# Windowed cross-attention on one core: tiles handled in pairs, one-hot rows from a matmul, squares from a rectified copy

### What does this kernel compute?

```python
def rmsnorm(x, gamma):
    return x * lax.rsqrt(jnp.mean(x * x, axis=-1, keepdims=True) + EPS_RMS) * gamma
q = split(rmsnorm(x_tokens, gamma_q) @ Wq.T)
kn = rmsnorm(ctx, gamma_kv)
k, v = split(kn @ Wk.T), split(kn @ Wv.T)
mask = (jnp.abs(ctx_pos - ctx_index_per_token[:, :, None]) <= 1)[:, None]
scores = jnp.einsum('bhqd,bhkd->bhqk', q, k) / math.sqrt(hd)
w = jnp.where(mask, jnp.square(jax.nn.relu(scores)), 0.0)
denom = jnp.maximum(w.sum(-1, keepdims=True), EPS_DEN)
out = jnp.einsum('bhqk,bhkd->bhqd', w / denom, v)
return x_tokens + merge(out) @ Wo.T
```

### What does the change do?

The path for near indices becomes a program of its own, fully unrolled, with constant waits. Its unit is a pair of tiles: column splits, query projection and copy, score reduction, weighing, transposes, splits, output projection, copy and residual take two tiles in one instruction or one hand-over. The products with the keys and the copies of the values stay per tile. Output work follows two pairs later. The one-hot matrix of a batch comes from one matmul with a two-row contraction, whose result ScalarE turns into zeros and ones; the indices of all batches are loaded once, into two rows per batch. ScalarE writes a rectified copy of the scores to PSUM, and VectorE multiplies it with the scores; sums and reciprocals also go to PSUM.

```diff
-                nc.scalar.activation(far[:, :], idx_pairs[:, pair, :], ACT.Abs, bias=minus_row[:, :]).then_inc(far_ready, 1)
...
-                nc.scalar.activation(onehot[:, i:i + 2, :].rearrange("p i t -> p (i t)"), far[:, :], ACT.Relu,
-                                     bias=1.0, scale=-1.0).then_inc(onehot_ready, 2)
...
-                sp.dma_start(idx_bc[:, b, :], idx_cols[b].partition_broadcast(P)).then_inc(idx_loaded, 16)
...
+            for n in range(2):
+                sp.dma_start(spread_i32[n:P:32, :, :],
+                             idx_cols.rearrange("(h q) s -> q h s", h=2)).then_inc(spread_here, 16)
...
+                def make_onehot(b):
+                    bank = v_ps[:, 1, :] if b == 0 else kv_ps[:, :]
+                    act.wait_ge(spread_done, b + 1)
+                    if b >= 2:
+                        act.wait_ge(tile_v, TPB * (b - 1))
+                    nc.scalar.activation(onehot_near[:, b % 2, :], bank, ACT.Relu, bias=one_less[:, :]).then_inc(onehot_made, 1)
...
+                def rectify(g):
+                    act.wait_ge(scored, g + 1)
+                    if g + 1 < NP:
+                        act.wait_ge(pair_q, g + 2)
+                    nc.scalar.activation(rect_ps, score[:, g % 2, :], ACT.Relu).then_inc(rectified, 1)
...
-                    nc.vector.scalar_tensor_tensor(w_raw[:, :, :], score[:, both, :], 0.0, score[:, both, :],
-                                                   ALU.max, ALU.mult).then_inc(squared_ready, 1)
...
+                def square(g):
+                    dve.wait_ge(rectified, g + 1)
+                    nc.vector.tensor_tensor(w_raw[:, :], rect_ps, score[:, g % 2, :], ALU.mult).then_inc(squared, 1)
...
+                def product(g, s):
+                    dve.wait_ge(pair_q, g + 1)
+                    dve.wait_ge(tile_k, 2 * g + s + 1)
+                    nc.vector.tensor_tensor(
+                        prod[:, s, :].rearrange("p (j d) -> p j d", j=WIN),
+                        k_win[:, 0:WIN * D].rearrange("p (j d) -> p j d", j=WIN),
+                        q_sb[:, g % 2, s * D:(s + 1) * D].unsqueeze(1).to_broadcast([P, WIN, D]),
+                        ALU.mult).then_inc(tile_prod, 1)
...
+                def reduce(g):
+                    dve.wait_ge(tile_prod, 2 * g + 2)
+                    nc.vector.tensor_reduce(score[:, g % 2, :],
+                                            prod[:, :, :].rearrange("p s n -> p (s n)").rearrange("p (a d) -> p a d", d=HD),
+                                            AX.X, ALU.add).then_inc(scored, 1)
...
+                for g in range(NP):
...
+                    if u is not None:
+                        kv_low(u, u)
+                        if u + 1 < B:
+                            context_low(u + 1, u + 1)
+                    if g >= 1:
+                        square(g - 1)
...
+                        sums(g - 1)
...
+                    product(g, 0)
...
+                    if g >= 1:
+                        bound(g - 1)
...
+                        invert(g - 1)
...
+                        normalize(g - 1)
+                    product(g, 1)
...
+                    if g >= 2:
+                        attention_low(g - 2)
+                    reduce(g)
...
+                def spread(b):
+                    h, q = b // 4, b % 4
...
+                    bank = v_ps[:, 1, :] if b == 0 else kv_ps[:, :]
+                    nc.tensor.matmul(bank, spread_st[32 * q:32 * q + 2, :], spread_mv[32 * q:32 * q + 2, h, :],
+                                     start=True, stop=True).then_inc(spread_done, 1)
...
+                for g in range(NP):
+                    keys(g, 0)
+                    values(g, 0)
...
+                    if g >= 2:
+                        transpose_sum(g - 2)
+                    keys(g, 1)
+                    values(g, 1)
+                    if g % 2 == 1 and g // 2 + 1 < B:
+                        spread(g // 2 + 1)
+                    if g + 1 < NP:
+                        query(g + 1)
...
+                    if u is not None:
+                        kv_project(u)
+                    if g >= 2:
+                        project_out(g - 2)
```

More of the change, by code:

```diff
@@ L30 @@
 NT = B * TPB
+NP = NT // 2
 WIN = 3
@@ L44 @@
 PARTS = ((0, 0), (1, 0), (0, 1))
[L47 to L69, removed]
+BLOCKS = list(range(-1, NBLK - 1))
 def is_first(n):
@@ L110, in over_batches, with made_in @@
         body(b)
+def made_in(g):
+    b = {0: 1, 1: 2}.get(g, g // 2 + 2 if g % 2 == 0 else None)
+    return b if b is not None and b < B else None
 def window_attention(nc, x_rows, x_cols, ctx_rows, ctx_cols, idx_cols, idx_all, gammas, wq, wkv, wo, out):
@@ L237, in window_attention @@
         kv_ready = sem("kv_ready")
+        hi_ready = sem("hi_ready")
+        lo_ready = sem("lo_ready")
+        table_loaded = sem("table_loaded")
+        x_squared = sem("x_squared")
+        stored = sem("stored")
+        spread_here = sem("spread_here")
+        col_ready = sem("col_ready")
+        spread_zero = sem("spread_zero")
+        spread_step = sem("spread_step")
+        spread_ready = sem("spread_ready")
+        spread_done = sem("spread_done")
+        onehot_made = sem("onehot_made")
         cT_squared = sem("cT_squared")
@@ L246, in window_attention @@
         first_high = sem("first_high")
-        hi_ready = sem("hi_ready")
-        lo_ready = sem("lo_ready")
-        table_loaded = sem("table_loaded")
+        cols_high = sem("cols_high")
+        cols_split = sem("cols_split")
+        q_done = sem("q_done")
+        pair_q = sem("pair_q")
+        tile_k = sem("tile_k")
+        tile_v = sem("tile_v")
+        tile_prod = sem("tile_prod")
+        tile_v_copied = sem("tile_v_copied")
+        scored = sem("scored")
+        rectified = sem("rectified")
+        squared = sem("squared")
+        summed = sem("summed")
+        bounded = sem("bounded")
+        inverted = sem("inverted")
+        pair_w = sem("pair_w")
+        pair_wv = sem("pair_wv")
+        pair_aT = sem("pair_aT")
+        pair_ahigh = sem("pair_ahigh")
+        pair_asplit = sem("pair_asplit")
+        pair_o = sem("pair_o")
+        pair_copied = sem("pair_copied")
+        pair_res = sem("pair_res")
+        last_wv = [sem(f"last_wv{s}") for s in range(2)]
+        last_aT = [sem(f"last_aT{s}") for s in range(2)]
+        last_ahigh = [sem(f"last_ahigh{s}") for s in range(2)]
+        last_asplit = [sem(f"last_asplit{s}") for s in range(2)]
+        last_o = [sem(f"last_o{s}") for s in range(2)]
+        last_res = [sem(f"last_res{s}") for s in range(2)]
+        xT_high = sem("xT_high")
+        xT_split = sem("xT_split")
+        idx_loaded = sem("idx_loaded")
+        ctx_squared = sem("ctx_squared")
         onehot_ready = sem("onehot_ready")
-        far_ready = sem("far_ready")
-        x_squared = sem("x_squared")
         q_ready = sem("q_ready")
@@ L293, in window_attention, with either @@
         block = stack.enter_context(nc.Block())
-        def either(eng, run):
+        def either(eng, near, other):
             eng.wait_ge(flag_ready, 1)
@@ L355, in place_table, with near, store @@
                     sp.dma_start(dst[BLK:P, j, :].bitcast(F32), kv_lo[j:j + BLK, :].bitcast(F32)).then_inc(table_loaded, 16)
[L357 to L366, removed]
-                def body(b):
[L368 to L373, removed]
+            def near():
+                def store(g):
+                    sp.wait_ge(pair_res, g + 1)
+                    sp.dma_start(out[g // 2][:, 2 * (g % 2):2 * (g % 2) + 2, :],
+                                 x_sb[:, 2 * g:2 * g + 2, :]).then_inc(stored, 16)
+                for g in range(2):
+                    sp.wait_ge(cols_split, g + 1)
+                    load_columns(g + 2)
+                for g in range(NP):
+                    u = made_in(g - 1) if g >= 1 else None
+                    if u is not None:
+                        sp.wait_ge(hi_ready, u + 1)
+                        place_table(u, u)
+                    if g + 4 < NP:
+                        sp.wait_ge(cols_split, g + 3)
+                        load_columns(g + 4)
+                    if g % 2 == 0 and g // 2 + 1 < B:
+                        load_rows(g // 2 + 1)
+                    if g >= 4:
+                        store(g - 4)
+                for g in range(NP - 4, NP - 1):
+                    store(g)
+                for s in range(2):
+                    sp.wait_ge(last_res[s], 1)
+                    sp.dma_start(out[B - 1][:, 2 + s:3 + s, :], x_sb[:, NT - 2 + s:NT - 1 + s, :]).then_inc(stored, 16)
+                sp.wait_ge(stored, 16 * (NP + 1))
@@ new lines, in other, with load_index, load_context, store @@
+            def other():
+                def load_index(b):
+                    if not is_first(b):
+                        sp.wait_ge(onehot_ready, b * TPB)
+                    sp.dma_start(idx_bc[:, :], idx_cols[b].partition_broadcast(P)).then_inc(idx_loaded, 16)
```

(193 more changed lines are left out.)

845 lines of the change are left out of this document (491 added, 354 removed).

### What did one profiled run look like?

How to read it: one execution, slowest core, us unless ns; L and a number is a source line. 1 busy time by engine, 2 the same in 40 slices (tenths; PEclk the granted TensorE clock), 3 DMA queues, 4 the chain that set the end, 5 groups by cost and what they waited for, 6 DMA issues and landing times.

```text
span 143.9 us, 3330 instructions
## 1 busy us (share of the span) xinstructions
PE 119.8 (83%) x876; PEld 107.3 (75%) x876; DVE 116.7 (81%) x226; ACT 101.0 (70%) x280; POOL 95.8 (67%) x105
## 2 busy tenths in 40 slices
PE   0969499898998899899989999999798879996820
PEld 0858279677988798879888988888697768895720
DVE  2372956999969999999899979997899889999620
ACT  4443768877879888968897879885898579873200
POOL 4151822294978497959795979597859797957700
PEclk9999959999999999999999999999999999999996
DMA  3899500846852588349834883578169830101060
GB/s 51 290 249 317 196 0 9 203 107 163 194 214 55 149 204 324 73 121 192 329 91 122 207 318 71 137 207 313 42 144 205 311 113 0 73 0 73 17 217 10
DMA packets 12064, 21.98 MB, mean 153 GB/s; under 512 B 1808, under 2 KB 2832, under 8 KB 12048
## 3 DMA queue, kind: packets, MB, share of 16 engines
q1 hardware_dynamic: 12048, 21.80, 53.1%
HBM read 12.09 MB, written 4.19 MB: 113 GB/s over the span
## 4 chain that ended last, share of the span: by engine, by line
DVE 26%; PE 20%; DMA 18%; issue 12%; ACT 11%; SPq 8%; ACTq 1%; DVEq 1%
DMA idx_bc<-idx_cols 16%; DVE prod L837 7%; DVE score L847 6%; SPq L355 6%; PE kv_ps L892 4%; PE q_ps L892 3%; DVE kv_lo L712 3%; PE a_ps L967 2%; PE o_ps L892 2%; DVE w_raw L744 2%; DVE aT_hl L726 2%; PE a_ps L925 2%; ACT far L518 2%; SPq L309 2%; ACT aT_hl L528 2%
## 5 line engine op out<-in xcount | busy, mean ns | idle before, releaser
L279 POOL TENSOR_TENSOR wv<-v_sb,w_sb 128x768 f32<-128x768 f32 x31 | 47.3, 1526 | 20.6 <-DVE w_sb L765 12.1
L892 PE MATMUL o_ps<-wo_hl,aT_hl 128*128 128x256 f32 x180 | 28.3, 292 | 7.0 <-DVE aT_hl L726 7.0
L411 POOL TENSOR_TENSOR xT_hl<-xT,xT_hl 128x256 fp32r<-128x256 f32 x32 | 24.6, 769 | 12.9 <-ACT xT_hl L512 12.7
L892 PE MATMUL q_ps<-wq_hl,xT_hl 128*128 128x256 f32 x192 | 30.3, 293 | 1.6 <-issue 1.6
L837 DVE TENSOR_TENSOR prod<-k_ps,q_sb 128x768 f32<-128x768 f32 x32 | 29.6, 926 | 2.2 <-PE k_ps L951 0.8
L892 PEld LDWEIGHTS o_ps<-wo_hl,aT_hl 128*128 128x128 f32 x180 | 23.1, 188 | 10.5 <-DVE aT_hl L726 10.3
L847 DVE TENSOR_REDUCE score<-prod 128x48 f32<-128x768 f32 x32 | 30.3, 948 | 0.6
L623 ACT ACTIVATE v_sb<-v_ps 128x768 f32<-128x768 f32 x32 | 25.7, 804 | 2.2 <-PE v_ps L951 2.2
L892 PEld LDWEIGHTS q_ps<-wq_hl,xT_hl 128*128 128x128 f32 x192 | 25.1, 190 | 2.4 <-issue 2.2
L967 PE MATMUL a_ps<-ident,wv 128*128 128x128 f32 x180 | 24.6, 273 | 1.2 <-DVE wv L279 0.9
L967 PEld LDWEIGHTS a_ps<-ident,wv 128*128 128x128 f32 x180 | 20.8, 140 | 4.6 <-DVE wv L279 1.1
(11 more groups left out here) (81 smaller groups left out, 140.4 us busy)
## 6 DMA issues: line engine op xcount, KB each, us to landing
xT<-x_cols SPq DMA_DIRECT2D x16, 256.0 KB, 3.9
x_sb<-x_rows SPq DMA_DIRECT2D x8, 512.0 KB, 5.6
out<-x_sb SPq DMA_DIRECT2D x16, 256.0 KB, 3.9
table<-kv_hi SPq DMA_DIRECT2D x21, 128.0 KB, 2.4
table<-kv_lo SPq DMA_DIRECT2D x21, 128.0 KB, 2.4
idx_bc<-idx_cols SPq DMA_DIRECT2D x8, 256.0 KB, 4.7
o_sb<-wkv SPq DMA_DIRECT2D x1, 512.0 KB, 3.8
cT<-ctx_cols SPq DMA_DIRECT2D x1, 396.0 KB, 8.7
```

What stands on the lines that cost most here:

```text
L279: return engine.tensor_tensor(wv[:, i % 2, :].rearrange("p (a d) -> p a d", d=HD), v_sb[:, i, :].rearrange("p (a d) -> p a d", d=HD), w_sb ...
L411: nc.gpsimd.tensor_tensor(xT_hl[:, i, 1, :, :], xT[:, i, :, :], xT_hl[:, i, 0, :, :].bitcast(F32), ALU.subtract).then_inc(xT_split, 1)
L892: last = nc.tensor.matmul(to, columns[:, x, k, :], weights_hl[:, y, k, :], start=(n == 0 and k == 0), stop=(n == len(PARTS) - 1 and k == K ...
```

### How long did it take before?

| quantity | value |
|---|---|
| time, median of 3 runs | 142.95 us (141.08 to 143.1) |
| span of the profiled execution | 143.9 us |
| TensorE matmul busy | 119.8 us (83%) |
| VectorE busy | 116.7 us (81%) |
| ScalarE busy | 101.0 us (70%) |
| GpSimd busy | 95.8 us (67%) |
| largest entries of the chain that ended last | VectorE 26%, TensorE 20%, DMA 18% (indices alone 16%), issue 12%, ScalarE 11% |

### What happened to the run time?

Slower: a run takes 6.1% more time than it did.

The changed kernel takes 150.74 us (median of 4 runs, 150.29 to 151.99), the kernel before 143.02 us beside it (4 runs, 141.08 to 145.98): ratio 1.0614, 95% interval 1.0511 to 1.0717. It is slower by about 6%. A time is about 2 us longer than the span of its trace (150.57 us for a span of 148.6 us). Single executions of the kernel before scatter from 140.9 to 146.2 us; medians take all executions, a ratio takes only the undisturbed ones, and where too few of these are left no ratio is given.

What follows compares the result with a forecast made beforehand. The prediction took VectorE, with TensorE nearly full beside it, to bound the middle: 142.95 us before, minus 7 for the full pairs, plus 1 for the last, gives 137 us, with 131.5 to 143 holding 8 times in 10.

Steps and rivals of the forecast that it cites:

- The price of the rectified copy: ScalarE between reduction and squares: at most 0.52 us, with hand-overs about 0.6 us, set against VectorE's savings.
- VectorE as the limit: Middle of the kernel: VectorE nearly full, its rows adding up to 7.2 us a pair before the change.
- The relief of VectorE: VectorE, each pair: squares from 1137 ns to about 0.25 us, 0.9 us less; paired reduction and split save 0.3 us.
- The floor of TensorE: Middle of the kernel: TensorE, busy 18.2 of 20 us, needs at least near 6.55 us a pair.
- The middle: Some 13 full pairs: VectorE at 6.6 us a pair, level with TensorE, gaining 0.55 us each, 7 us.
- The start is level: Start of the kernel: no gain or loss expected there.
- One microsecond for the end: Last pair, reduced as a whole: gives back one reduction of 0.95 us, counted as 1 us.
- The rival in the prediction: Hand-overs of pairs: longer waits cost another 0.6 us, pair stays at 7.2 us, time 144 us; no chance of its own.

### Why was the prediction wrong?

It said 137 us, 6 less than before; the kernel takes 150.74 us, 7.7 more.

**The main cause.** The rectified copy, the small ScalarE step that prepares the squares for VectorE, stands at the wrong place in ScalarE's order. It waits there behind the output copy of an older pair, which can start only when TensorE has finished the last work of the current pair. With nothing but this copy moved ahead of the output copy, the kernel took 142.8 us, 8 us less, and was level with the kernel before (ratio 1.0066, 0.9975 to 1.0157). With the copy behind, a ring closes in every pair: output projection, output copy, rectified copy, squares, product, second keys, query, output projection. VectorE stood idle 1.0 us a pair for the copy (7.9 us in eight pairs) and TensorE's weight loads about 0.5 us for the product (4.0 us in eight); the pair took 7.16 us instead of 6.54.

**The price of the rectified copy: the step that failed.** It was put at 0.52 us, or 0.6 with its hand-overs, by the length of a wider ScalarE operation, and added to VectorE's own time. The copy itself takes 0.25 us. What counted was what stands ahead of it in the queue: in one pair the scores lay ready at 63.12 us and the copy began at 64.17, half a microsecond after the output copy in front of it (63.67 us). And the idle time was not VectorE's alone; through the product it reached TensorE. A step that is moved to another engine was priced by its length, without reading its place.

**VectorE as the limit: read too high.** It was put at 7.2 us a pair before, by adding up its rows. These rows make 43.7 us in a stretch of 43.1, because neighbouring operations overlap at their ends; busy it was 39.67 us, 6.6 a pair. In six pairs of the kernel after it was busy 34.49 of 42.94 us, 5.75 a pair.

**The relief of VectorE: right.** The squares were to fall from 1137 ns to about 250; they took 258. Reducing and splitting two tiles at once was to save 0.15 us each; it saved 0.155 (1741 ns against two of 948) and 0.146 (680 against two of 413). The Trainium skill, in "SBUF — State Buffer", section "Who interferes with whom", says that a VectorE instruction with two inputs in SBUF contends with a GpSimd instruction that reads SBUF, and one with at most one such input, outside VectorE's two-port modes, does not. The traces agree: with both inputs in SBUF the squares took 1.40 us under a GpSimd operation and ended with it; with one input in PSUM they took 0.26 us under a GpSimd operation. So by these rows the length of 1137 ns was mostly waiting, and it can move: with the squares computed from SBUF again in the pair program, and sums and reciprocals there too, the squares met no GpSimd operation and took 252 ns, but the weights and the bound (the floor put under the sums) met one and took 1.1 us more together, and the kernel took 149.27 us.

**The floor of TensorE: right.** 6.55 us a pair was read from its busy share before; with the copy early, TensorE was busy 20.0 of 20 us and the pair took 6.54.

**The middle: half.** Some 13 pairs were to give 0.55 us each, 7 us in all (7.2 less 6.6 is 0.6). From the fourth pair to the last product a second trace of the kernel before took 88.42 us, the change 85.09, 3.3 less; with the copy early it was 78.27, 10.1 less (10.15).

**"The start is level": wrong.** By the fourth pair the change is 5.6 us behind the second trace of the kernel before (43.84 against 38.28 us) and 3.8 behind the first (40.05). TensorE stood still for 3.3 us before the second keys of the second pair, and then its granted clock fell to 0.50, which is 1.2 of 2.4 GHz, from about 27.5 to 34.3 us; twelve query matmuls took 2.86 us there and 1.58 in the next pair. The late copy has a part in this too: with the copy early the fourth pair came at 42.02 us, 1.8 earlier. Putting the second pair's first product first on VectorE did not help the time (150.97 us); the next query then waited for the weights of the pair before. What would shorten the rest of the start was not found, and its cause stays open.

**One microsecond for the end: too little.** From the last product on it was 19.7 us against 15.4 (142.1 - 126.70). In the kernel before, the squares began 1.98 us after the start of the last product, in the one after 5.87 us: the reduction covers two tiles, and the split of the pair before stands ahead of the squares and waits 2.05 us. Reordering these brought the squares to 4.12 us, and the rest to 18.4 us in one trace; its times (149.26 to 153.51 us) don't settle it.

These three make up the difference of the spans: start +5.6, middle -3.3, end +4.3, together 6.5 us (148.6 - 142.1). So a gain in the middle was there, 10 us instead of the 7 that were forecast, but two thirds of it were lost to the order of one copy, and the start and the end, put at nothing and 1 us, took 10 us. With the copy early the kernel still lies 5.8 us above the 137 that were forecast (142.8 us): its fourth pair comes 3.7 us behind the second trace of the kernel before (42.02 against 38.28), and its end is 4.1 us longer (19.5 against 15.4).

**The rival in the prediction** was near: waits at hand-overs of pairs, with keys waiting for the product and VectorE for ScalarE, that keep the pair at 7.2 us. That is what happened in the middle; its 144 us left out the start and the end.

### What carries over to other kernels?

When a small step moves to another engine, read what stands ahead of it in that engine's queue and what releases that; put it where its input is ready, not at the end of the loop body. A ring in the chain of waits, from one engine's last work of a round back to its first of the next, shows such a place. A coarser unit saves fixed parts in the middle and can cost at the end, where the whole unit is waited for. The Trainium skill, in "Perfetto Trace Analysis", section "Optimizing Scalar/DVE Operations", says that breaking up instructions may let work finish sooner where VectorE or ScalarE is not saturated but causes bubbles on other engines. The last pair here, with its squares 5.87 us behind the product instead of 1.98, looks like such a place; no run here broke its reduction up.

### What did the runs show of the hardware?

- A small VectorE operation with both inputs in SBUF was long where a GpSimd operation was under way when it began, and short where none was. The squares took 1.40 us beside a GpSimd operation in the kernel before and 252 ns without one in the pair program; the weights took 243 ns without one in the kernel before and 876 beside one when their reciprocals were back in SBUF. The long ones ended about 0.1 us behind the GpSimd operation. With one input in PSUM the squares took 258 ns beside one.
- TensorE's granted clock fell to half after a stand of 3.29 us; it also fell where the stand was broken into 1.18 and 1.42 us. In one trace of the kernel before it fell in the start, in the other it stood at 1.00 from 16 to 43 us.
- The first product came at 17.6 to 17.8 us in three traces of the pair program and at 19.3 to 19.8 in three others, though the edits between them lie behind it. The traces show where the time went: the first four matmuls of the first table took 1.19 to 1.20 us in the three early ones and 2.08 in the three late ones, while the granted clock is given as 1.00 in all six. What decides it is not shown.
